# A compressed interaction network: the second copy of a layer's output moves from TensorE to ScalarE, and the fields' copies are cut in halves on two queues

## The diff under test

Channels stand on partitions 0-63 and again on 64-127, so ScalarE can write `xk` itself, in two activations; the matrix, the extra buffer and TensorE's doubling go. The weights of layers 1 and 2 and the fields' copies follow that order: a copy of 128 partitions becomes two of 64, the lower from SyncE's queue, the upper from ScalarE's, behind its high part of the same group. In layer 0 the three bands stand on partitions 3f + r, so that six transfers per tile become two; the last chunk has 117 rows in place of 78, with zero weights.

```diff
-WRAPPED = DELTAS - 1 + FIELDS
+SPARE_BAND = BANDS - 1
+WRAPPED = BANDS * PAIR_CHUNKS - 1 + FIELDS
...
-        return LAST_PAIR_ROWS if c == PAIR_CHUNKS - 1 else PAIR_ROWS
-    return P
+    return PAIR_ROWS if layer == 0 else P
...
+        def load_half(engine, i, q, k, half):
+            first = first_field(k)
+            n = min(PIECE, FIELDS - first - PIECE)
+            fields = x0_bcast[half * HALF:(half + 1) * HALF, k * PIECE:k * PIECE + n, :].rearrange("p c n -> p (c n)")
+            engine.dma_start(fields, source(i, first + half * PIECE, q, [[0, HALF], [1, n * COLS]]))\
+                .then_inc(bcast_loaded[k], 16)
+        def load_alone(engine, i, q):
+            engine.dma_start(x0_bcast[:, TWIN, :], source(i, ALONE, q, [[0, P], [1, COLS]]))\
+                .then_inc(bcast_loaded[0], 16)
...
             def load_pair(i, q):
-                for r in range(BANDS):
-                    run = BAND_CHUNKS[r] * COLS
-                    band = x0_pair[r * FIELDS:(r + 1) * FIELDS, 0:BAND_CHUNKS[r], :].rearrange("p c n -> p (c n)")
-                    sp.dma_start(band, source(i, r * PAIR_CHUNKS, q, [[COLS, FIELDS], [1, run]]))\
-                        .then_inc(pair_loaded, 16)
-                    sp.dma_start(x0_stack[r * FIELDS:(r + 1) * FIELDS, :],
-                                 source(i, 0, q, [[COLS, FIELDS], [1, COLS]])).then_inc(pair_loaded, 16)
+                bands = [[COLS, FIELDS], [PAIR_CHUNKS * COLS, BANDS], [1, PAIR_CHUNKS * COLS]]
+                sp.dma_start(x0_pair[:, :, :].rearrange("p c n -> p (c n)"), source(i, 0, q, bands))\
+                    .then_inc(pair_loaded, 16)
+                sp.dma_start(x0_stack[:, :], source(i, 0, q, [[COLS, FIELDS], [0, BANDS], [1, COLS]]))\
+                    .then_inc(pair_loaded, 16)
-            def load_bcast(i, q, k):
-                first = first_field(k)
-                n = min(PIECE, FIELDS - first - PIECE)
-                pairs = x0_bcast[:, k * PIECE:k * PIECE + n, :].rearrange("p c n -> p (c n)")
-                sp.dma_start(pairs, source(i, first, q, [[0, HALF], [PIECE * COLS, 2], [1, n * COLS]]))\
-                    .then_inc(bcast_loaded[k], 16)
-                if n < PIECE:
-                    sp.dma_start(x0_bcast[:, TWIN, :], source(i, ALONE, q, [[0, P], [1, COLS]]))\
-                        .then_inc(bcast_loaded[k], 16)
...
                         sp.wait_ge(product_ready, number(i, second[(k + 1) * PIECE // GROUP - 1]) + 1)
-                        load_bcast(*((i, q + 1) if q < TILES - 1 else (i + 1, 0)), k)
+                        to = (i, q + 1) if q < TILES - 1 else (i + 1, 0)
+                        load_half(sp, *to, k, 0)
+                        if k == 0:
+                            load_alone(sp, *to)
...
             def feed(layer, q, contracted):
                 act.wait_ge(product_used, contracted)
-                nc.scalar.activation(xk_once[HALF:P, :], z_of(q)[0:HALF, :], ACT.Relu,
-                                     bias=bias[layer][0:HALF, :]).then_inc(xk_once_ready[layer + 1], 1)
+                for half in range(2):
+                    last = nc.scalar.activation(xk[layer + 1][half * HALF:(half + 1) * HALF, :], z_of(q)[0:HALF, :],
+                                                ACT.Relu, bias=bias[layer][0:HALF, :])
+                last.then_inc(xk_ready[layer + 1], 1)
...
                                 high_part(i, group)
+                            if next_zeroth and group.layer == 2 and group.g % 2:
+                                to = (i, q + 1) if q < TILES - 1 else (i + 1, 0)
+                                if q == TILES - 1 and group.g == 1:
+                                    act.wait_ge(x0t_stored, STORES * (i + 2))
+                                act.wait_ge(product_ready, number(i, group) + 1)
+                                load_half(act, *to, group.c // PIECE, 1)
                             if group.g == EVAC_AFTER:
                                 then()
...
-            def feed_twice(layer, tile):
-                pe.wait_ge(xk_once_ready[layer], tile + 1)
-                nc.tensor.matmul(xk[layer][:, :], twice[:, :], xk_once[:, :], start=True, stop=True)\
-                    .then_inc(xk_ready[layer], 1)
```

More of the change, by code:

```diff
@@ L38 @@
 PAIR_CHUNKS = (DELTAS + BANDS - 1) // BANDS
-BAND_CHUNKS = (PAIR_CHUNKS, PAIR_CHUNKS, DELTAS - 2 * PAIR_CHUNKS)
 PAIR_ROWS = BANDS * FIELDS
-LAST_PAIR_ROWS = (DELTAS - BANDS * (PAIR_CHUNKS - 1)) * FIELDS
-WRAPPED = DELTAS - 1 + FIELDS
+SPARE_BAND = BANDS - 1
+WRAPPED = BANDS * PAIR_CHUNKS - 1 + FIELDS
 GROUP = 2
@@ L72, in rows @@
 def rows(layer, c):
-    if layer == 0:
-        return LAST_PAIR_ROWS if c == PAIR_CHUNKS - 1 else PAIR_ROWS
-    return P
+    return PAIR_ROWS if layer == 0 else P
 class Group:
@@ L278, in build @@
         xk = [None, ps("xk1", [P, COLS]), ps("xk2", [P, COLS])]
-        xk_once = sb("xk_once", [P, COLS])
-        twice = sb("twice", [P, P])
         wt1_ctx = sb("wt1_ctx", [P, HID1])
@@ L324, in build @@
         z_evac = [sem(f"z{l}_evac") for l in range(3)]
-        xk_once_ready = [None, sem("xk1_once_ready"), sem("xk2_once_ready")]
         xk_ready = [None, sem("xk1_ready"), sem("xk2_ready")]
         w_twin_loaded = sem("w_twin_loaded")
-        twice_loaded = sem("twice_loaded")
         summed_10 = sem("summed_10")
@@ L335, in build, with source @@
         y_stored = sem("y_stored")
+        def source(i, row, q, dims):
+            at = x0t_dram[i, q, row, :]
+            return bass.AP(at.tensor, at.offset, dims)
+        def load_half(engine, i, q, k, half):
[7 more added lines that the diff above has]
+                .then_inc(bcast_loaded[0], 16)
         block = ctx.enter_context(nc.Block())
@@ L342, in _ @@
             sp.dma_start(ident[:], t["ident"]).then_inc(ident_loaded, 16)
-            sp.dma_start(twice[:], t["twice"]).then_inc(twice_loaded, 16)
             def store_x0t(i, pairs_used=None):
@@ L357, in store_x0t @@
                 sp.wait_ge(x0t_stored, STORES * (i + 1))
-            def source(i, row, q, dims):
-                at = x0t_dram[i, q, row, :]
-                return bass.AP(at.tensor, at.offset, dims)
             def load_pair(i, q):
-                for r in range(BANDS):
-                    run = BAND_CHUNKS[r] * COLS
-                    band = x0_pair[r * FIELDS:(r + 1) * FIELDS, 0:BAND_CHUNKS[r], :].rearrange("p c n -> p (c n)")
-                    sp.dma_start(band, source(i, r * PAIR_CHUNKS, q, [[COLS, FIELDS], [1, run]]))\
-                        .then_inc(pair_loaded, 16)
-                    sp.dma_start(x0_stack[r * FIELDS:(r + 1) * FIELDS, :],
-                                 source(i, 0, q, [[COLS, FIELDS], [1, COLS]])).then_inc(pair_loaded, 16)
-            def load_bcast(i, q, k):
-                first = first_field(k)
-                n = min(PIECE, FIELDS - first - PIECE)
-                pairs = x0_bcast[:, k * PIECE:k * PIECE + n, :].rearrange("p c n -> p (c n)")
-                sp.dma_start(pairs, source(i, first, q, [[0, HALF], [PIECE * COLS, 2], [1, n * COLS]]))\
-                    .then_inc(bcast_loaded[k], 16)
-                if n < PIECE:
-                    sp.dma_start(x0_bcast[:, TWIN, :], source(i, ALONE, q, [[0, P], [1, COLS]]))\
-                        .then_inc(bcast_loaded[k], 16)
+                bands = [[COLS, FIELDS], [PAIR_CHUNKS * COLS, BANDS], [1, PAIR_CHUNKS * COLS]]
[3 more added lines that the diff above has]
+                    .then_inc(pair_loaded, 16)
             store_x0t(0)
@@ L387, in _ @@
             for k in range(PIECES):
-                load_bcast(0, 0, k)
+                load_half(sp, 0, 0, k, 0)
+                if k == 0:
+                    load_alone(sp, 0, 0)
             sp.wait_ge(product_ready, START_GROUPS)
@@ L444, in low_part @@
                     .then_inc(lo_ready[ON_POOL], 1)
-            nc.gpsimd.memset(xk_once[0:HALF, :], 0.0)
             nc.gpsimd.memset(wt1_ctx[:, :], 0.0)
@@ L494, in _ @@
             for r in range(BANDS):
-                chunks, first = BAND_CHUNKS[r], r * PAIR_CHUNKS
-                part = slice(r * FIELDS, (r + 1) * FIELDS)
+                first = r * PAIR_CHUNKS
+                chunks = min(PAIR_CHUNKS, DELTAS - first)
+                part = slice(r, PAIR_ROWS, BANDS)
                 act.dma_start(w0_sum[part, 0:chunks, :],
@@ L505, in _ @@
                     .then_inc(cin_w_loaded, 16)
+            for w in (w0_sum, w0_swapped):
+                act.dma_start(w[SPARE_BAND:PAIR_ROWS:BANDS, PAIR_CHUNKS - 1, :], t["w0_none"])\
+                    .then_inc(cin_w_loaded, 16)
             for w, name in ((w1, "w1"), (w2, "w2")):
@@ L511, in _ @@
                         n = min(PIECE, FIELDS - first)
-                        act.dma_start(w[j:P:2, k * PIECE:k * PIECE + n, :], by_field[:, first:first + n, :])\
+                        act.dma_start(w[j * HALF:(j + 1) * HALF, k * PIECE:k * PIECE + n, :],
```

(33 more changed lines are left out.)

## The computation

```python
e = jnp.stack([tbl_0[ids[:, 0]], ..., tbl_38[ids[:, 38]]], axis=1)      # 2048 x 39 x 16
xk = x0 = e
for idx, (W, b) in enumerate(params):                                   # three layers of 128 channels
    z = jnp.einsum('bhd,bkd,hks->bsd', x0, xk, W) + b[None, :, None]
    z = jax.nn.relu(z)
    if idx != n_layers - 1:
        half = z.shape[1] // 2
        xk = z[:, :half, :]
        direct.append(z[:, half:, :])
    else:
        direct.append(z)
logit = jnp.sum(jnp.concatenate(direct, axis=1), axis=-1)
h = jnp.concatenate([logit, dense_ctx], axis=1)
h = jnp.maximum(h @ W_top1 + b_top1, 0.0)
h = jnp.maximum(h @ W_top2 + b_top2, 0.0)
y = h @ W_top3
```

## Where the time went without the edit

| | before |
|---|---|
| time, median of 3 (lowest to highest) | 2586.16 us (2585.62 to 2587.59) |
| the profiled execution: its time, its span | 2588.73 us, 2586.9 us |
| TensorE busy | 2476.9 us, 96% |
| VectorE busy | 2244.9 us, 87% |
| GpSimd busy | 2130.7 us, 82% |
| ScalarE busy | 1293.9 us, 50% |
| doubling products, line 832 | 134.3 us in 256 records (two for each fp32 product) |
| SyncE's DMA queue | 461.35 MB, 58.6% of 16 engines' span |
| a copy of 1,024 KB into `x0_bcast` | 9.6 us from issue to landing (median) |

### Profiler output for the unedited kernel

The page is one execution under the profiler, slowest core; times in us unless marked ns, Lnnn a source line. Parts: engine busy times, 40 slices in busy tenths (PEclk is TensorE's granted clock), DMA queues, the critical chain, the costliest instruction groups (busy, mean ns, idle before and its releaser), DMA issues.

```text
span 2586.9 us, 32534 instructions
## 1 busy us (share of the span) xinstructions
PE 2476.9 (96%) x8896; PEld 1597.8 (62%) x8896; DVE 2244.9 (87%) x2042; ACT 1293.9 (50%) x1504; POOL 2130.7 (82%) x1303
## 2 busy tenths in 40 slices
PE   0599999999999999999999999999999999999998
PEld 0366666666666666666666666666666666666665
DVE  1599989899888989989899888989989899888986
ACT  1255545445455555545545455545545545455543
POOL 6698888888887888889888888988889888886654
PEclk9999999999999999999999999999999999999999
DMA  4757657566666647657566666647656666666631
GB/s 90 174 197 223 185 161 218 150 203 212 160 194 206 187 157 221 191 156 214 153 205 207 171 188 205 197 144 220 202 150 209 164 201 200 186 179 199 213 126 72
DMA packets 122575, 471.44 MB, mean 182 GB/s; under 512 B 26091, under 2 KB 58030, under 8 KB 82291
## 3 DMA queue, kind: packets, MB, share of 16 engines
q1 hardware_dynamic: 93520, 461.35, 58.6%
q0 software_dynamic: 19968, 5.15, 2.3%
q10 hardware_dynamic: 9059, 4.60, 0.7%
HBM read 463.34 MB, written 7.61 MB: 182 GB/s over the span
## 4 chain that ended last, share of the span: by engine, by line
PE 81%; DMA 10%; DVE 2%; POOL 2%; issue 2%; SPq 2%; ACT 1%; DVEq 0%; POOLq 0%; ACTq 0%
PE z_bank L864 31%; PE z_bank L840 15%; PE z_bank L877 15%; PE z_bank L879 14%; DMA x_bcast<-x0t_scratch 8%; PE xk L832 3%; PE side L896 2%; POOL gathered_x L434 2%; DMA x_stack<-x0t_scratch 1%; PE side L904 1%; DVE split_products L728 1%; DVE products L728 1%; ACT product_hi L574 1%; DMA x0t_scratch<-hid 0%; ACT direct L593 0%
## 5 line engine op out<-in xcount | busy, mean ns | idle before, releaser
L442 POOL TENSOR_TENSOR product_lo<-products,product_hi 128x1024 fp32r<-128x1024 f32 (+1 forms) x640 | 1522.6, 2397 | 288.0 <-ACT product_hi L574 276.4
L728 DVE TENSOR_TENSOR products<-xk,x_bcast 128x1024 f32<-128x1024 f32 x1024 | 1210.8, 1211 | 97.2 <-DMA x_bcast<-x0t_scratch 54.1
L574 ACT CAST product_hi<-products 128x1024 fp32r<-128x1024 f32 (+1 forms) x640 | 672.0, 1050 | 868.9 <-DVE products L728 839.5
L864 PE MATMUL z_bank<-products,w_whole 128*128 128x512 f32 (+2 forms) x2176 | 1026.0, 594 | 3.9 <-DVE products L728 3.7
L877 PE MATMUL z_bank<-product_hi,w_hi 128*128 128x512 f32 (+1 forms) x1920 | 853.9, 454 | 31.4 <-ACT product_hi L574 31.1
L840 PE MATMUL z_bank<-product_lo,w_hi 128*128 128x512 f32 (+1 forms) x1920 | 727.8, 460 | 2.2 <-POOL product_lo L442 2.2
L434 POOL DMA_INDIRECT gathered_x<-in_tbl,ids_now x624 | 601.9, 965 | 143.6 <-issue 129.3
L879 PE MATMUL z_bank<-product_hi,w_lo 128*128 128x512 f32 (+1 forms) x1792 | 704.7, 393 | 0.0
L864 PEld LDWEIGHTS z_bank<-products,w_whole 128*128 128x128 f32 (+2 forms) x2176 | 405.8, 189 | 313.8 <-issue 265.6
L840 PEld LDWEIGHTS z_bank<-product_lo,w_hi 128*128 128x128 f32 (+1 forms) x1920 | 355.6, 189 | 227.7 <-issue 129.5
L877 PEld LDWEIGHTS z_bank<-product_hi,w_hi 128*128 128x128 f32 (+1 forms) x1920 | 361.9, 189 | 189.3 <-issue 79.9
(11 more groups left out here) (34 smaller groups left out, 536.8 us busy)
## 6 DMA issues: line engine op xcount, KB each, us to landing
x_bcast<-x0t_scratch SPq DMA_DIRECT2D x256, 1024.0 KB, 9.6
x_pair<-x0t_scratch SPq DMA_DIRECT2D x128, 546.0 KB
x_bcast<-x0t_scratch SPq DMA_DIRECT2D x64, 768.0 KB
x_pair<-x0t_scratch SPq DMA_DIRECT2D x64, 468.0 KB
x_bcast<-x0t_scratch SPq DMA_DIRECT2D x64, 256.0 KB
x_stack<-x0t_scratch SPq DMA_DIRECT2D x192, 78.0 KB
gathered_x<-in_tbl,ids_now POOLq DMA_INDIRECT x624, 7.9
x0t_scratch<-x0t SPq DMA_DIRECT2D x16, 256.0 KB
```

The source lines that it names most:

```text
L442: nc.gpsimd.tensor_tensor(product_lo[0:r, at, 0:group.n, :], product_of(i, group, group.c, group.n), product_hi[0:r, at, 0:group.n, :].bit ...
L574: nc.scalar.copy(product_hi[0:r, at, 0:group.n, :], product_of(i, group, group.c, group.n))\
L728: last = nc.vector.tensor_tensor(product_of(i, group, c, n), a.unsqueeze(1).broadcast_to([r, n, COLS]), b, ALU.mult)
L864: last = nc.tensor.matmul(z_now, w_whole[0:r, place[which, c], :], product_of(i, group, c, 1)[:, 0, :], start=(c == 0), stop=(ends and lat ...
```

## Forecast, written ahead of the run

TensorE was taken to bound the loop: 2586 us, less about 115 for 128 doubling products, plus 35 given back at about half a microsecond per tile, makes about 2506 us, between 2462 and 2565.

## Timing with the edit

Run time went up by 11.3%.

The changed kernel takes 2875.51 us (median of four runs, 2871.36 to 2893.07) against 2586.47 us before: a ratio of 1.1128, with a 95% interval of 1.1112 to 1.1145. It is slower by 289 us. The profiled execution, of 2893.07 us with a span of 2891.3 us, is the longest of the four.

The account below looks back on a forecast made before the run.

Parts of the forecast that it names:

- the copies' bytes hardly change: Fields' copies: bytes stay nearly the same; with the other give-backs, about half a microsecond per tile, 35 us, was allowed.
- late issue of the upper halves: ScalarE issues upper halves after its high part, 1 to 2 us later; 54.1 us of VectorE's waits are for these copies already.
- The loss that the forecast allowed for: VectorE waits 3 to 4 us more per tile for fields, ending near 2640 us; chance of slower 0.10.
- The doubling product: TensorE's queue, twice per tile: each costs 0.9 to 1.0 us, so removing 128 saves about 115 us.
- given back: About half a microsecond per tile, 35 us of the 115, lost to later sums, late upper halves and VectorE's waits.
- The margin that the forecast gave VectorE: VectorE's 2023 us leave it only some 4% below the new TensorE time, so each wait counts more.
- The two activations: ScalarE makes each field output with two activations of 0.69 us, and only then the direct half.
- the later sums: VectorE's sum and the second layer's first product come about 0.7 us later, hidden while TensorE has zeroth-layer work.

## Afterwards

### Why the prediction was wrong

It forecast 2506 us, a gain, and the kernel took 2875.51.

- **The copies.** The step that failed is "the copies' bytes hardly change", with only a late issue of the upper halves to pay for. It priced a copy by its bytes, but a copy onto 64 neighbouring partitions runs at about half the rate: 205 to 254 GB/s in the changed kernel, with its DMA engines fully busy, against 389 to 410 before. This is the main cause. With the copies interleaved over 128 partitions again, all from SyncE's queue, and the rest of the change kept (so that the time is right, but not the output), the kernel took 2561.2 us, 314 less. The kernel before, given such blocks and nothing else, took 3116.0 us; given transfers of the same size onto even and odd partitions, it took 2586.1, as before (one run each). The window in which the copies must land was tight already: VectorE waited 59.5 us for them before and 331.9 after.
- **The loss that the forecast allowed for** was that late upper halves, or two queues sharing the same engines, make VectorE wait 3 to 4 us more per tile, with an end near 2640 us. It had the right victim, VectorE waiting for fields, but the wrong mechanism: with both halves on SyncE's queue, issued together, the kernel took 2918.2 us (one run), so neither is to blame. It was also too small. The halved copies alone, without the second cause below, gave 2753.9 us, and VectorE waited 366.8 us for them, 5.7 us per tile in place of 0.9.
- **A cause that no step had:** VectorE's loop was moved by one instruction when two additions became one, and from then on each jump back to the loop's head fetched instructions over the DMA engines (81 packets in the instruction queue, where there were 15). VectorE stood still for 172.4 us in 13 stops, one for each jump, and its next instruction came 8.5 to 9.3 us after the branch, where it had been 0.3. One instruction more ahead of the loop took the changed kernel to 2753.9 us (122 less), and the one with the old copies from 2561.2 to 2491.4 (70 less). The stops are longer in the changed kernel, 13 us for 6, where the DMA engines that carry the fetch are busy with the slow copies; that this is why was not tried apart.
- **The doubling product** was priced about rightly, as far as the runs tell. With the old copies and no fetch in the loop TensorE is busy 112.5 us less than before (2364.4 against 2476.9), near the 115 that the forecast took for the 128 products, and the kernel is 95 us faster, so that some 20 us of the 115 are given back where 35 were forecast. That kernel also has the merged pair transfer, which was not tried alone, so the 95 us are not the doubling's for certain. What is given back is elsewhere than forecast: TensorE waits 32.0 us for GpSimd's low parts (2.2 before), and not for the copies (VectorE waits 3.2 us for them). The chain that ended last runs through GpSimd for 65% of the span, where it ran through TensorE for 81% before. The margin that the forecast gave VectorE, 4% below the new TensorE time, is 5% by its own figures; nothing hangs on it.
- **The two activations** in place of one, and the later sums, show as 63 tiles in place of 34 in which VectorE waits for the direct half (153.5 us in all, 140.6 before). What they cost of the gain was not tried apart.

### What to carry to other kernels

Price a transfer by the partitions that it writes, not by its bytes alone: before a copy is cut by halves of the partitions, measure one in each layout, since partitions 0-63 or 64-127 alone were written at about half the rate of all 128, or of every other one. A layout that lets a compute engine write its own halves can cost more in the copies that must match it than it saves. One transfer onto all 128 partitions that reads one run of fields 64 times and then the next 64 times would give the layout of the change as well; no run tried how fast it is. And after any edit ahead of a hardware loop, look at the instruction queue's packets: where they grow with the number of passes (81 in place of 15 here), try the loop at another place. Why one instruction was enough here is not shown.

### What the runs showed of the hardware that was not expected

- Transfers onto 39 neighbouring partitions were slow too: in the kernel before, the stretch of the pair transfers ran at 163 to 210 GB/s with the DMA engines busy, and one merged transfer onto 117 partitions at 328. With the old copies behind the merged transfer, a piece of 1,024 KB landed in 6.0 us in place of 9.6; what that is worth in time was not tried alone.
- One instruction ahead of a loop was worth 70 us of 2561, and 122 of 2876, with no change in the loop itself.
- In a long stop of VectorE the TensorE clock fell. TensorE ran out of products within the window 620 to 624 us of the changed kernel; the granted clock was 0.91 in the next 4 us and 0.50 (1.2 of 2.4 GHz) in the 4 after. Over the execution it was 0.942, against 0.997 before. With the old copies and no fetch it is 0.999. The lower clock is a consequence here and not the cause of the loss: in the changed kernel VectorE waited 8.0 us for TensorE's products and 16.0 for the direct halves, against 331.9 for copies.
